# The order of DMA issues on SyncE around the first attention: keys and values in pieces among the stores, second query weights ahead of the last stores

## The chip, the cores and the metric

The kernel runs on one core of a Trainium2 chip. The metric is the device time of one execution in microseconds (us). The core has five engines that run side by side and wait for each other through semaphores: TensorE (PE; its weight loads are PEld), VectorE (DVE), ScalarE (ACT), GpSimd (POOL) and SyncE (SP), which here issues every DMA.

## The reference, cut to what matters

Two layers, each a cross attention and a feed-forward part, with a layer norm ahead of each and a residual behind it, on `x` of 4 batches x 256 tokens x 512. The context has 64 tokens per batch.

```
x = x + L0_xattn(layernorm(x), ctx)   # 32 heads of 128, 4 key/value heads; keys from ctx and x itself
x = x + L0_ffn(layernorm(x))          # a linear map and 8 low-rank experts, the best 2 taken
x = x + L1_xattn(layernorm(x), ctx)   # 32 heads of 128, 8 key/value heads; keys from ctx alone
x = x + L1_ffn(layernorm(x))          # gate, up and down of width 1792
```

The change lies in the first attention: `q = xn Wq`, `k = [x; ctx] Wk`, `v = [x; ctx] Wv`, softmax of `q k / sqrt(128)` over 320 keys, times `v`, times `Wo`.

## The kernel before, in words

**Precision.** Each matrix product is made of three matmuls: every operand is split into a high part and a low part (the rest), and high x high, low x high and high x low are summed. So each weight and each intermediate goes through a copy (the high part, on ScalarE or GpSimd) and a subtraction (the low part, on VectorE or GpSimd).

**The first stage: key and value blocks.** The keys and values of both attentions come from 12 chunks of weights (`chunks`, each 128 x 1024) in 48 blocks (`kv_blocks`, numbers n = 0 to 47, `NB` = 48). One block is one accumulator of 128 x 256 or 128 x 512. Blocks 0 to 17 hold keys (those of the first attention end at 15), 18 to 27 the values of heads 0 and 1 of the first attention (chunk 5), 28 and 29 keys of the second (chunk 6), 30 to 39 the values of heads 2 and 3 of the first (chunk 7), 40 to 47 the values of the second (chunks 8 to 11). `N0` = 40, and `LATE` = `NB` - 4 = 44: the blocks 44 to 47 are made by TensorE among the first steps of the first attention (`late_block`).

A block goes through the engines like this. TensorE makes it in one of four accumulators in PSUM; block n waits until the value of block n - 4 has been taken out (`kv_block`). ScalarE copies it out (`kv_val`, lines 794 and 797, "the value") and writes the high part into one of four buffers of a ring (line 801, "the staging copy"); for n of 4 and more that waits until the store of block n - 4 has landed (`kv_stored[n % 4]`). VectorE writes the low part (line 1067). SP then stores the buffer in HBM (`store`, lines 426 to 447), since the blocks of all heads don't fit on the chip.

The weights come in chunks through a ring of three buffers: `chunk_in(c)` (line 399) is issued by SP at the first block of chunk c - 3, so chunk 9 at block 28, chunk 10 at block 30 and chunk 11 at block 40. ScalarE splits a chunk (line 779) in its own order behind a block given by `split_after`: chunk 9 behind block 30, chunk 11 behind block 42. ScalarE can't go on with block 31 before chunk 9 has landed.

**The first attention** has 64 steps (16 pairs of heads x 4 batches). It reads the keys and values of one head from HBM: `load_k(g, b)` (lines 460 to 464) is two DMAs, 256 KB of token keys and 64 KB of context keys; `load_v(hp, hh, b)` (lines 466 to 474) is three, 256 KB and twice 32 KB. The query weights of a pair of heads are two DMAs of 256 KB (`load_wq(p, j)`, line 454), the output weights one of 512 KB (`load_wo(p)`, line 458); each waits until the raw buffer has been split by GpSimd (lines 665 and 668 for the query weights, 675 and 677 for the output weights). GpSimd also normalizes the probabilities (lines 694 and 698), in one order written out by hand: the split of the next query weights stands ahead of the normalizations of a step.

**SP's order.** SP runs one list in order, and an instruction that waits holds all behind it. Its loop over n issues the chunk load that is due, then the store of block n, then, at n = 30, the first block of chunk 7, all keys and values of the first head in one go, and now and then two small stores of a bias row (line 521):

```
for n in range(NB):
    ...
    store(n)
    if c == 7:
        for r in range(4):
            sp.wait_ge(kv_stored[r], stored(blocks_through(5), r))
        for b in range(B):
            load_k(0, b)
            load_v(0, 0, b)
```

Here `c` is the chunk if block n is its first block, and `stored(m, r)` is the count that the stores of the blocks below m give to buffer r. Behind the loop SP loads the weights of the pairs 1 to 4 (`for dp in range(PPG)`, with `PPG` = 4), so the second query weights go out behind the store of block 47.

Of the kernel before, what the change touches and what calls it, by code (L numbers as in the profile page):

```python
# [26 lines left out]
B, L, D = 4, 256, 512  # L27
# [20 lines left out]
PPG = PAIRS // KV0  # L48
# [5 lines left out]
def wait(eng, sem, count):  # L54

    if isinstance(count, int) and count <= 0:
        return
    eng.wait_ge(sem, count)


def build(nc, x, ctxT, wq0, wk0, wv0, wo0, wbT, bb, rl, lbT, wq1T, bq, wkv1, bkv, wo1, bo,
          gateT, upT, downT, gs, us, ds, out):
    with ExitStack() as ctx:
# [3 lines left out]
        def sem(name):  # L67
            return ctx.enter_context(nc.semaphore(name))
# [158 lines left out]
        kv_stored = [sem(f"kv_stored{n}") for n in range(4)]  # L227
# [128 lines left out]
        def bias_group(n):  # L356

            c, kind, h, _, _ = kv_blocks[max(n - 3, 0)]
            return h if n >= 3 and kind == "kc" and chunks[c][0] == 1 else None


        kv_stores = [2 if kind == "vc" else 1 for _, kind, _, _, _ in kv_blocks]

        def stored(n, slot):

            return 16 * sum(k for m, k in enumerate(kv_stores[:n]) if m % 4 == slot)

        def starts(n):

            c = kv_blocks[n][0]  # L370
            return c if c not in [blk[0] for blk in kv_blocks[:n]] else None

        def blocks_through(c):

            return 1 + max(n for n, blk in enumerate(kv_blocks) if blk[0] == c)

        split_after = {4: 12, 5: 13, 6: 16, 7: 18, 8: 28, 9: 30, 10: 40, 11: 42}
        LATE = NB - 4
# [5 lines left out]
        def staged(n, w):  # L384

            return stage1[:, :, n % 4, 0:w] if n >= N0 else stage[:, :, n % 4, 0:w]
# [6 lines left out]
        def _(sp):  # L393
            def chunk_in(c):
                if c == 3:
                    sp.wait_ge(head_split, 4)
                if c >= 4:
                    sp.wait_ge(kvw_split, c - 3)
                sp.dma_start(kvw_raw[:, c % 3, :], kvw_src[c]).then_inc(kvw_in[c % 3], 16)
# [17 lines left out]
            def const_loads():  # L417
                for dst, src in ((gs_sb, gs), (us_sb, us)):
                    sp.dma_start(dst[:], src).then_inc(const_in, 16)
                for n, src in enumerate((bb, bo)):  # L420
                    sp.dma_start(bias_raw[n:n + 1], src.partition_broadcast(1)).then_inc(bias_in, 16)
                sp.dma_start(rl_raw[:], rl).then_inc(const_in, 16)
                for j in range(2):
                    sp.dma_start(wq_raw[:, j, :], wq0[j]).then_inc(a0.wq_in[j], 16)

            def store(n):

                c, kind, h, part, w = kv_blocks[n]
                y = chunks[c][0]
                sp.wait_ge(kv_split, n + 1)  # L430
                st, done = staged(n, w).bitcast(F32), kv_stored[n % 4]
                if kind == "kx":
                    sp.dma_start(kscr0[h, :, :, 2 * part:2 * part + 2, :].rearrange("p z b k -> p z (b k)"),
                                 st).then_inc(done, 16)
                elif kind == "kc":
                    dst = kcscr0[h] if y == 0 else kscr1[h]
                    sp.dma_start(dst.rearrange("p z b k -> p z (b k)"), st).then_inc(done, 16)
                elif kind == "vT":
                    sp.dma_start(vscr1[h].rearrange("p z b k -> p z (b k)"), st).then_inc(done, 16)
                elif kind == "vx":  # L440
                    sp.dma_start(vscr0[h // 2, :, part // TPB, part % TPB].rearrange("p z h d -> p z (h d)"),
                                 st).then_inc(done, 16)
                else:
                    for half in range(2):
                        sp.dma_start(vcscr0[h // 2, :, 2 * part + half].rearrange("p z h d -> p z (h d)"),
                                     st[S2 * half:S2 * half + S2]).then_inc(done, 16)
# [5 lines left out]
            def load_wq(p, j):  # L452
                wait(sp, a.wq_split[j], p)
                sp.dma_start(wq_raw[:, j, :], wq0[2 * p + j]).then_inc(a.wq_in[j], 16)

            def load_wo(p):
                wait(sp, a.wo_split, p)
                sp.dma_start(wo_raw[:], wo_rows[p]).then_inc(a.wo_in, 16)

            def load_k(g, b):  # L460

                wait(sp, a.scores, UNITS * (B * (PPG * g - 1) + b + 1) if not isinstance(g, int) or g else 0)
                sp.dma_start(K[:, :, b, 0:L].bitcast(F32), kscr0[g, :, :, b, :]).then_inc(a.k_in[b], 16)
                sp.dma_start(K[:, :, b, L:KEYS].bitcast(F32), kcscr0[g, :, :, b, :]).then_inc(a.k_in[b], 16)

            def load_v(hp, hh, b):

                g = 2 * hp + hh
                wait(sp, a.pv, B * (PPG * g - 1) + b + 1 if not isinstance(g, int) or g else 0)
                sp.dma_start(V[:, b, 0:KT - 1].rearrange("p t z d -> p (t z) d").bitcast(F32),  # L470
                             vscr0[hp, :, b, :, :, hh, :].rearrange("p t z d -> p (t z) d")).then_inc(a.v_in[b], 16)
                for z in range(2):
                    sp.dma_start(V[S2 * z:S2 * z + S2, b, KT - 1, 0, :].bitcast(F32),  # L473
                                 vcscr0[hp, :, b, z, hh, :]).then_inc(a.v_in[b], 16)
# [28 lines left out]
            for n in range(NB):  # L503
                c = starts(n)
                if c is not None and 1 <= c < len(chunks) - 3:
                    chunk_in(c + 3)
                if c == 4:
                    const_loads()
                    load_wo(0)
                store(n)  # L510
                if c == 7:
                    for r in range(4):
                        sp.wait_ge(kv_stored[r], stored(blocks_through(5), r))
                    for b in range(B):
                        load_k(0, b)
                        load_v(0, 0, b)
                g = bias_group(n)
                if g is not None:
                    sp.wait_ge(kb_split, g + 1)
                    for z in range(2):  # L520
                        sp.dma_start(kbscr[g, :, z].rearrange("b h k -> h b k"),
                                     kbst[0:GH, g % 2, z].bitcast(F32).rearrange("h (b k) -> h b k", b=B)
                                     ).then_inc(kb_stored[g % 2], 16)

            for r in range(4):
                sp.wait_ge(kv_stored[r], stored(N0, r))
            for dp in range(PPG):
                load_wq(dp + 1, 0)
                load_wq(dp + 1, 1)
                load_wo(dp + 1)  # L530
# [1321 lines left out]
```

## Time and profile before

| what | us |
|---|---|
| median of 3 runs | 1408.11 |
| lowest and highest run | 1405.65 and 1408.27 |
| the profiled execution, own time | 1408.36 |
| its span in the trace | 1406.2 |
| TensorE busy | 1351.0 |
| VectorE busy | 863.1 |
| ScalarE busy | 708.6 |
| GpSimd busy | 506.0 |

Times in the rows further down are microseconds from the start of the span. A row of the timeline gives start, duration, engine, source line, operation, tensors (out<-in) and, in brackets, how long the engine had stood idle before it and which instruction ended that. SPq is SP's own queue, where a row is an issue of a DMA; a row with "x5" is several instructions merged, the time between them included. The granted clock is given as a share of 2.4 GHz.

### The profile page before, as it was taken

Reading aid. Unit: us, or ns where it says so; the run is one execution under the profiler, and the core shown is the slowest. Engines: PE = TensorE matmul, PEld = TensorE weight load, DVE = VectorE, ACT = ScalarE, POOL = GpSimd, SP = SyncE. Lnnn points to the kernel's source line nnn. Section 1 sums busy time; section 2 is a strip of 40 time slices with the busy share of each in tenths; the row PEclk is TensorE's granted clock in tenths of the full one; section 3 lists DMA queues with packets and bytes.
Section 4 is the critical chain, followed back from the end, with each engine's and each line's share of the span. In section 5 each row is a group of like instructions: output and inputs, shape, how many; then the busy total and the mean of one; then the engine's idle time right before and its main releaser. Section 6 shows DMA issues by size and latency. Waiting matters only on the chain.

```text
span 1406.2 us, 25138 instructions
## 1 busy us (share of the span) xinstructions
PE 1351.0 (96%) x7480; PEld 1178.7 (84%) x7480; DVE 863.1 (61%) x1826; ACT 708.6 (50%) x1929; POOL 506.0 (36%) x797
## 2 busy tenths in 40 slices
PE   6978999999999999999999898999999989999998
PEld 6877888888888888888888687999999967888886
DVE  6434666666666666666666766777777785335333
ACT  5555545445455454454545325766766653333332
POOL 2103554455544545545444105555555310001001
PEclk9999999999999999999999999999999998999999
DMA  6683000121012111121000203222222012332331
GB/s 220 237 255 116 31 29 26 52 67 30 22 39 69 34 30 30 45 73 32 25 4 1 76 1 120 80 70 79 79 79 79 19 60 68 101 100 90 98 104 67
DMA packets 79910, 99.68 MB, mean 71 GB/s; under 512 B 15410, under 2 KB 46194, under 8 KB 79732
## 3 DMA queue, kind: packets, MB, share of 16 engines
q1 hardware_dynamic: 79860, 99.05, 22.6%
q8 instruction: 26, 0.43, 0.1%
q14 instruction: 24, 0.20, 0.0%
HBM read 82.18 MB, written 16.84 MB: 70 GB/s over the span
## 4 chain that ended last, share of the span: by engine, by line
PE 90%; DVE 3%; DMA 2%; ACT 2%; SPq 1%; issue 1%; POOL 0%; POOLq 0%; ACTq 0%; DVEq 0%
PE bank L1428 27%; PE bank L1430 26%; PE bank L1429 26%; PE bank L1540 6%; PE bank L1574 1%; PE bank L1575 1%; DMA vscr<-arena 1%; PE bank L1693 1%; PE bank L1467 1%; DVE xn L1098 1%; DVE xnT_lo L1105 1%; PE bank L1686 0%; DMA prob<-wk 0%; DVE arena L1067 0%; SPq L473 0%
## 5 line engine op out<-in xcount | busy, mean ns | idle before, releaser
L1428 PE MATMUL bank<-arena 128*128 128x320 f32 (+2 forms) x952 | 344.1, 361 | 12.0 <-POOL prob L698 5.4
L1430 PE MATMUL bank<-arena 128*128 128x320 f32 (+2 forms) x952 | 338.8, 356 | 0.0
L1429 PE MATMUL bank<-arena 128*128 128x320 f32 (+2 forms) x952 | 337.7, 355 | 0.0
L1166 DVE TENSOR_REDUCE negmax<-bank 128x1 f32<-128x320 f32 x256 | 125.6, 491 | 221.8 <-PE bank L1430 221.8
L879 ACT ACTIVATE arena<-bank 128x384 fp32r<-128x384 f32 x256 | 125.7, 491 | 247.1 <-PE bank L1540 246.8
L1428 PEld LDWEIGHTS bank<-arena 128*128 128x128 f32 x952 | 180.0, 189 | 46.0 <-issue 12.8
L1428 PE MATMUL bank<-xnT_hi,arena 128*128 128x512 f32 x512 | 212.1, 414 | 2.9 <-DVE xnT_lo L1105 2.9
L1429 PEld LDWEIGHTS bank<-arena 128*128 128x128 f32 x952 | 180.3, 189 | 32.2
L1430 PE MATMUL bank<-xnT_lo,arena 128*128 128x512 f32 x512 | 201.9, 394 | 0.0
L1429 PE MATMUL bank<-xnT_hi,arena 128*128 128x512 f32 x512 | 201.7, 394 | 0.0
L1430 PEld LDWEIGHTS bank<-arena 128*128 128x128 f32 x952 | 179.9, 189 | 23.5
L694 POOL TENSOR_SCALAR prob<-prob,rinv 128x64 f32<-128x64 f32 x256 | 81.3, 318 | 326.0 <-DVE rinv L1197 326.0
L1189 DVE TENSOR_TENSOR arena<-bank,arena 128x384 fp32r<-128x384 f32 x256 | 140.7, 550 | 24.5 <-ACT arena L879 24.5
L698 POOL TENSOR_SCALAR prob<-prob,rinv 128x320 f32<-128x320 f32 x256 | 136.6, 534 | 43.3 <-POOL prob L694 43.3
L887 ACT ACTIVATE prob<-bank,negmax 128x320 f32<-128x320 f32 x256 | 134.0, 523 | 2.2 <-DVE negmax L1166 2.0
L1540 PE MATMUL bank<-ident,prob 128*128 128x128 f32 x768 | 125.3, 272 | 0.0
L1428 PE MATMUL bank<-arena,xnT_hi 128*128 128x256 f32 (+1 forms) x384 | 113.1, 295 | 3.2 <-DVE arena L1338 1.4
L1430 PEld LDWEIGHTS bank<-xnT_lo,arena 128*128 128x128 f32 x512 | 96.9, 189 | 21.1
L1428 PEld LDWEIGHTS bank<-xnT_hi,arena 128*128 128x128 f32 x512 | 97.3, 190 | 18.6 <-DVE xnT_lo L1105 3.1
L1430 PE MATMUL bank<-arena,xnT_hi 128*128 128x256 f32 (+1 forms) x384 | 112.6, 293 | 0.0
L1429 PE MATMUL bank<-arena,xnT_lo 128*128 128x256 f32 (+1 forms) x384 | 112.6, 293 | 0.0
L1429 PEld LDWEIGHTS bank<-xnT_hi,arena 128*128 128x128 f32 x512 | 97.6, 191 | 16.2
(150 smaller groups left out, 2440.8 us busy)
## 6 DMA issues: line engine op xcount, KB each, us to landing
wo_raw<-wo SPq DMA_DIRECT2D x24, 512.0 KB, 3.6
wq_raw<-wq SPq DMA_DIRECT2D x32, 256.0 KB, 2.7
wq_raw<-wq1T SPq DMA_DIRECT2D x32, 256.0 KB, 2.7
prob<-gateT SPq DMA_DIRECT2D x28, 256.0 KB, 2.8
prob<-upT SPq DMA_DIRECT2D x28, 256.0 KB, 3.5
wo_raw<-downT SPq DMA_DIRECT2D x28, 256.0 KB, 2.6
vscr<-arena SPq DMA_DIRECT2D x24, 256.0 KB, 2.5
arena<-kscr SPq DMA_DIRECT2D x24, 256.0 KB, 3.2
```

The costliest lines, as they stand in the source:

```text
L694: pool.tensor_scalar(prob[:, r, keys:keys + S2], prob[:, r, keys - S2:keys], rinv[:, r, 0:1], 1.0, ALU.mult, ALU.mult).then_inc(a.norm, 1)
L698: pool.tensor_scalar(prob[:, r, 0:keys], prob[:, r, 0:keys], rinv[:, r, 0:1], 1.0, ALU.mult, ALU.mult).then_inc(a.norm, 1)
L879: act.activation(PT[:, 0, (k - 3) % 2, 0:nkt, u * P:(u + 1) * P], psT[u % 2][:, 0:nkt * P].rearrange("p (t q) -> p t q", t=nkt), ACT.Copy) ...
L887: act.activation(prob[:, r, 0:keys], psS[u % 2][:, 0:keys], ACT.Exp, bias=negmax[:, r, 0:1], accum_out=rowsum[:, r, 0:1]).then_inc(a.exp, 1)
L1098: dve.tensor_scalar(xn[:, tt % 4, :], xres[:, tt, :], mv[:, tt, 0:1], rstd[:, tt:tt + 1], ALU.subtract, ALU.mult).then_inc(ln_xn, 1)
L1105: dve.tensor_tensor(xnT_lo[:, :, tt * P:(tt + 1) * P], psLN[q][tt][:].rearrange("p (d t) -> p d t", d=DT), xnT_hi[:, :, tt * P:(tt + 1) * ...
L1166: dve.tensor_reduce(negmax[:, r, 0:1], psS[u % 2][:, 0:keys], AX, ALU.max, negate=True).then_inc(a.negmax, 1)
L1189: dve.tensor_tensor(PT[:, 1, (k - 3) % 2, 0:nkt, cols], psT[u % 2][:, 0:nkt * P].rearrange("p (t q) -> p t q", t=nkt), PT[:, 0, (k - 3) % ...
L1428: pe.matmul(dst, wT[0], mv_[0], start=first, stop=False)
L1429: pe.matmul(dst, wT[1], mv_[0], start=False, stop=False)
L1430: return pe.matmul(dst, wT[0], mv_[1], start=False, stop=last)
L1540: last = pe.transpose(psT[u % 2][:, kt * P:(kt + 1) * P], prob[:, r, kt * P:(kt + 1) * P], ident[:])
```

## The change

In SP's loop over the blocks, the keys of the first head are loaded in four pieces, one batch each, behind the stores of blocks 20, 22, 24 and 26, and the values in four pieces behind the stores of blocks 31, 34, 37 and 40. Ahead of the first key piece SP waits for the stores of the blocks up to the last one of chunk 1 (blocks 0 to 11), ahead of the first value piece for the blocks 0 to 27. The second query weights (pair 1) are loaded ahead of the store of block 44, the second output weights behind the store of block 45; the loop behind starts at pair 2. Every load, store and wait of the other engines stays.

```
                 if c == 4:
                     const_loads()
                     load_wo(0)
+                if n == LATE:
+                    load_wq(1, 0)
+                    load_wq(1, 1)
                 store(n)
-                if c == 7:
-                    for r in range(4):
-                        sp.wait_ge(kv_stored[r], stored(blocks_through(5), r))
-                    for b in range(B):
-                        load_k(0, b)
-                        load_v(0, 0, b)
+                if n == LATE + 1:
+                    load_wo(1)
+                if n in (20, 22, 24, 26):
+                    if n == 20:
+                        for r in range(4):
+                            sp.wait_ge(kv_stored[r], stored(blocks_through(1), r))
+                    load_k(0, n // 2 - 10)
+                if n in (31, 34, 37, 40):
+                    if n == 31:
+                        for r in range(4):
+                            sp.wait_ge(kv_stored[r], stored(blocks_through(5), r))
+                    load_v(0, 0, n // 3 - 10)
                 g = bias_group(n)
...
             for r in range(4):
                 sp.wait_ge(kv_stored[r], stored(N0, r))
-            for dp in range(PPG):
+            for dp in range(1, PPG):
                 load_wq(dp + 1, 0)
                 load_wq(dp + 1, 1)
                 load_wo(dp + 1)
```

## Rows read from the trace of the kernel before

**Rows 1.** The page, chain that ended last, shares of the span by engine.

```profile
PE 90%; DVE 3%; DMA 2%; ACT 2%; SPq 1%; issue 1%; POOL 0%; POOLq 0%; ACTq 0%; DVEq 0%
```

**Rows 2.** Busy time by stretch: length, engines (count), granted clock, DMA share, GB/s.

```profile
90.00:100.00 10.00, 3.42 (x25) 3.24 (x24) 0.71 (x2) 1.38 (x4) 0.00 (x0) 0.82 0.78 229
130.00:135.00 5.00, 1.13 (x4) 1.11 (x5) 0.00 (x0) 0.00 (x0) 3.82 (x7) 0.55 0.62 207
```

**Rows 3.** Timeline of TensorE around the first gap: blocks 35, 39, 40, then first scores.

```profile
85.10 0.28 PE L1428 MATMUL bank<-arena,xnT_hi 128*128 128x256 f32 x1
...
92.18 0.28 PE L1430 MATMUL bank<-arena,cT_hi 128*128 128x256 f32 x1
99.05 0.55 PE L1428 MATMUL bank<-cT_hi,arena 128*128 128x256 f32 x1 [6.58 <-ACT kv_val L797]
...
103.23 0.28 PE L1429 MATMUL bank<-cT_hi,arena 128*128 128x256 f32 x1
...
115.06 0.31 PE L1428 MATMUL bank<-arena 128*128 128x320 f32 x1
```

**Rows 4.** Timeline of ScalarE: split of chunk 9, value 31, staging copy 35.

```profile
83.24 1.06 ACT L779 ACTIVATE arena<-prob 128x1024 fp32r<-128x1024 f32 x1 [3.48 <-DMA prob<-wkv]
84.20 0.37 ACT L797 ACTIVATE kv_val<-bank 128x256 f32<-128x256 f32 x1
...
98.21 0.42 ACT L801 ACTIVATE arena<-kv_val 128x256 fp32r<-128x256 f32 x1 [9.63 <-DMA vscr<-arena]
```

**Rows 5.** Timeline of SP, DMA issues from block 20's bias row to the second query weights.

```profile
70.30 0.62 SPq L521 DMA_DIRECT2D kbscr<-arena  x2
72.06 3.52 SPq L441 DMA_DIRECT2D vscr<-arena  x5
76.14 2.62 SPq L445 DMA_DIRECT2D vcscr<-arena  x4
78.80 0.59 SPq L399 DMA_DIRECT2D prob<-wkv  x1
...
82.87 0.59 SPq L463 DMA_DIRECT2D arena<-kscr  x1
...
84.30 0.59 SPq L470 DMA_DIRECT2D arena<-vscr  x1
...
86.13 0.60 SPq L463 DMA_DIRECT2D arena<-kscr  x1
...
95.54 0.59 SPq L441 DMA_DIRECT2D vscr<-arena  x1
...
104.70 0.60 SPq L399 DMA_DIRECT2D prob<-wkv  x1
105.35 22.18 SPq L439 DMA_DIRECT2D vscr<-arena  x8
127.71 0.96 SPq L454 DMA_DIRECT2D wq_raw<-wq  x2
```

**Rows 6.** Timeline of TensorE around the second gap.

```profile
127.98 0.49 PE L1540 MATMUL bank<-ident,prob 128*128 128x128 f32 x3
133.87 0.60 PE L1428 MATMUL bank<-arena 128*128 128x320 f32 x1 [5.40 <-POOL prob L698]
...
137.71 0.31 PE L1428 MATMUL bank<-arena 128*128 128x320 f32 x1
```

**Rows 7.** Timeline of GpSimd: split of the second query weights.

```profile
130.66 0.62 POOL L665 TENSOR_SCALAR arena<-wq_raw 128x512 fp32r<-128x512 f32 x1 [6.07 <-DMA wq_raw<-wq]
```

**Rows 8.** Timeline of SP, the issue of one value store by itself.

```profile
75.21 0.36 SPq L441 DMA_DIRECT2D vscr<-arena  x1
```

**Rows 9.** Timeline of VectorE: low half of the first queries.

```profile
111.83 0.68 DVE L1175 TENSOR_TENSOR arena<-bank,arena 128x512 fp32r<-128x512 f32 x1
```

**Rows 10.** DMA issues of 63.65 to 64.2 and 72.6 to 73.4: us to landing.

```profile
vscr<-arena SPq DMA_DIRECT2D x1, 256.0 KB, 8.3
...
vscr<-arena SPq DMA_DIRECT2D x1, 256.0 KB, 2.2
```

## The prediction

> **What bounds the kernel now.** I read the chain that ended last first: TensorE is nine tenths of it, so time is won only where TensorE stands still or runs slowly [rows 1]. The table by stretch then shows two such places at the start: 90 to 100 us, where TensorE works 3.42 of 10 us, and 130 to 135 us, where it works 1.13 of 5; in both the granted clock is down, 0.82 and 0.55 on the mean, towards the lower of its two levels, 1.2 GHz [rows 2]. Both places come from the order in which SP issues DMAs.
>
> First gap. TensorE's last matmul of block 39 starts at 92.18 and takes 0.28, so it is done at 92.46; block 40 starts at 99.05, released by ScalarE's value of block 36 [rows 3]. ScalarE was itself held: its staging copy of block 35 waited 9.63 us for a store [rows 4], the store of block 31, which has to leave the buffer of the ring of four first. That store left SP only at 95.54, because from 82.87 to 95.54 SP issued the 20 loads of keys and values in one lump [rows 5]. 12.67 us of issue sat in front of a store whose block had its value at 84.20 + 0.37 = 84.57 [rows 4].
>
> Second gap. TensorE ends its transposes at 127.98 + 0.49 = 128.47 and starts again at 133.87, released by GpSimd's normalized probabilities [rows 6]. GpSimd runs in order and stood 6.07 us at the split of the second query weights, waiting for their load [rows 7]. SP issued that load at 127.71, right behind the store of block 47: the eight stores 40 to 47 fill 105.35 to 127.53, at some half a microsecond of issue each, the rest waiting [rows 5].
>
> **The change part by part, costed against the profiled execution** (span 1406.2 us, own time 1408.36 us, 0.25 us above the median of the three runs).
>
> *The lump goes.* Idle time of the first gap: 99.05 - 92.46 = 6.59 us. The clock adds to it: behind the gap 19 starts take 99.05 to 103.23, 4.18 us, while the 59 starts from 85.10 to 92.18 take 0.12 us each at the full clock [rows 3], so 19 would take 2.28. The loss is 1.90 us, and the place is worth 6.59 + 1.90 = 8.49 us.
>
> *Four key pieces go between stores 20 to 27.* A value piece takes SP 86.13 - 84.30 = 1.83 us; 12.67 / 4 - 1.83 leaves 1.34 for a key piece (82.87 to 84.30 is the first, 1.43) [rows 5]. Four are 5.36 us. SP has idle time there: 70.92 to 72.06 is 1.14 us; the five stores of 3.52 us are issued in about 0.36 each [rows 8], so 1.72 us is waiting; up to 76.14 another 0.56. Together 3.42, so if every idle moment could be filled SP would be 1.9 us late at 78.80, and if none, 5.4. Stepping store by store (a store goes when it is ready and SP is free) the pieces behind stores 22 and 24 fill the holes and the one behind store 26 doesn't, since stores 26 and 27 are bound by SP's issue already: I take 2.5 us, near the lower end.
>
> What is queued there is the load of weight chunk 9, issued at 78.80, for which ScalarE waits 3.48 us in order until 83.24 (4.44 us from issue to use) [rows 4, 5]. Behind it stands the value of block 31, done at 84.57, and block 35 on TensorE, which starts at 85.10, needs that: a slack of 0.53 [rows 3, 4]. So a new stall of 2.5 - 0.5 = 2.0 us. Its ends are 1.4 and 4.9 by SP's time; and nothing, if the chunk lands sooner by as much, because the lump no longer shares the DMA engines with it.
>
> *Four value pieces go behind stores 31, 34, 37 and 40.* Three of them, 5.5 us, come ahead of chunk 11. From store 31 to chunk 11 SP now takes 104.70 - 95.54 = 9.16 us [rows 5]; with 5.5 that is 14.7. Store 31 goes no earlier than value 31, 84.57 + 2.5 = 87.1, so chunk 11 is issued near 101.8. From that issue to the end of the low half of the first queries it is now 111.83 + 0.68 - 104.70 = 7.81 us [rows 5, 9]; so the first scores can start near 109.6. TensorE would be there at 115.06 - 8.49 + 2.0 = 108.6 [rows 3]. A further stall of 1.0 us. Its ends are nothing, as the 9.16 us hold waits that can shrink, and 4.9, if chunk 11 lands 3.9 later (8.3 against 4.4, below). The stores 32 to 39 are covered by the ring and by four accumulators in PSUM: eight blocks at 12 x 0.12 = 1.44 us, 11.5 us in all. If that cover went, the third rival is what happens.
>
> *The waits ahead of the pieces* are for stores that landed long before; the waits of the weight loads are for the splits of the first weights, which stand in GpSimd's order ahead of its first normalizations. I put them at nothing.
>
> *The second query weights go ahead of store 44, the output weights behind store 45.* The three DMAs, about 1.4 us of issue, take the place of waiting: SP waits most of the 22.18 us of these stores [rows 5], and what is queued behind, stores 44 to 47, has that slack. GpSimd could split 6.07 us sooner, at 130.66 - 6.07 = 124.59; from there to TensorE's start it took 133.87 - 130.66 = 3.21 us [rows 6, 7], so the results are there at 127.80, before TensorE asks at 128.47. The gap is worth 133.87 - 128.47 = 5.40 us of idle time and the slow clock behind it: 133.87 to 137.71 is 3.84 us [rows 6], of which the share of the first place, 1.90 / 4.18, is 1.7. Together 7.1 us. The ends are 5.4, if the clock falls here for another reason, and 7.1. What is late next is the load after these, whose wait is for a split now done earlier too; nothing.
>
> *The sum.* -8.5 + 2.0 + 1.0 - 7.1 = -12.6 us; 1408.36 - 12.6 = 1395.8 us. All later work keeps its order, so the shift lasts to the end.
>
> **The rivals.** *Both places close and nothing takes their place:* -8.5 - 7.1 = -15.6, 1392.8 us. For it: the DMA engines get rid of the lump just where chunk 9 and the stores compete with it, and SP has 3.4 us of holes. Against it: the slack of 0.53 us at block 35.
>
> *The first place is given back:* the pieces stand in the DMA rings ahead of stores and chunks. The trace shows how much that can do: a store issued at 63.7 behind other loads landed after 8.3 us, one issued near 73 after 2.2 [rows 10]. If chunk 9 lands 3.9 us later (8.3 against 4.44), the stall at block 35 is 2.0 + 3.9 = 5.9 us, long enough that the clock falls as it does in the gap of 5.4, for 1.9 more; with the 1.0 of the tail, -8.5 + 5.9 + 1.9 + 1.0 - 7.1 = -6.8, 1401.6 us. The Trainium skill, in "DMA: Bandwidth & Descriptors", section "Queues, rings and completion order", says that the semaphore of a DMA is raised by a write that lands only after every earlier write of the same DMA engine; by that rule a store behind a key piece reports late by the whole of the piece, and the trace agrees as far as the 8.3 against 2.2 us go. Against it: the store near 73 us found the rings empty enough to land in 2.2 us, so there is room for a piece there, and a piece is 320 KB where the store of 8.3 us stood behind several loads.
>
> *Slower:* the pieces keep the rings full from block 20 to block 39, and every store lands as late as the slow one. A buffer of the ring then comes round in 8.3 us of landing and an estimated 1.8 of two copies (0.42 each [rows 4]) and SP's turn, 10.1 us for four blocks, 2.53 us a block; the 19 blocks 21 to 39 take 48.0 us where their stores now take 104.70 - 72.06 = 32.6 [rows 5]. That is 15.4 more, less 7.1: 8.3 slower, 1416.7 us. It decides where 19 blocks exceed 32.6 + 7.1 = 39.7 us, 8.4 us for a round, a mean landing of 6.6 us. Against it: such a landing is seen behind a backlog only.
>
> *The change does nothing:* the pieces still go out late because waits ahead of them release late. Then 1408.4 us. Against it: GpSimd's 6.07 us end with the load alone [rows 7], and the stores waited for are old.
>
> **How the numbers follow.** The forecast 0.55 (its own range 1394 to 1399), both places closed 0.19, the first given back 0.18, slower 0.05, nothing 0.03. Forecast and first rival hold 0.74, so the range has to reach the second: 1401.7 above; below, 1392.8 less about 1.3 for the spread of the runs shown, 1391.5. About 0.2% (2.8 us) is what a measurement of this kernel can tell from no change. Faster 0.55 + 0.19 + 0.18 = 0.92, same 0.03, slower 0.05.
>
> **What would show it.** Right: no wait over 3 us in front of block 40; SP's loads of keys and values in eight pieces; a TensorE wait of about 2 us at block 35 with ScalarE waiting for chunk 9 longer than 3.48 us; first scores near 109.6 us instead of 115.06; GpSimd's split of the second query weights not waiting for a DMA, and no wait of TensorE for it. Wrong: a wait of over 4 us on a store of the ring between blocks 28 and 43, the clock down again before 100 us, or a gap left between 120 and 130 us.

## The result and the profile after

The changed kernel takes 1399.31 us (median of 4 runs, 1398.17 to 1400.5) against 1408.19 for the kernel before in the same runs: a ratio of 0.9937, 95% interval 0.9923 to 0.9951, so 8.9 us or 0.6% less. The forecast was 12.6 us less, 1395.8 us. The profiled execution takes 1399.58 us, its span 1397.5. Line numbers behind the change are 9 higher than before.

TensorE's timeline answers to [rows 3]: the last matmul of block 34, block 35, then block 40, the first scores and, for [rows 6], scores behind the second place.

```profile
82.58 0.28 PE L1437 MATMUL bank<-arena,bqs 128*4 128x256 f32 x1 [0.68 <-DVE arena L1076]
...
85.69 0.28 PE L1439 MATMUL bank<-arena,xnT_hi 128*128 128x256 f32 x1
89.64 0.58 PE L1437 MATMUL bank<-arena,xnT_hi 128*128 128x256 f32 x1 [3.68 <-ACT kv_val L806]
...
93.14 0.28 PE L1438 MATMUL bank<-arena,xnT_lo 128*128 128x256 f32 x1
...
98.41 0.28 PE L1437 MATMUL bank<-cT_hi,arena 128*128 128x256 f32 x1
...
113.23 0.38 PE L1437 MATMUL bank<-arena 128*128 128x320 f32 x1 [0.24 <-DVE arena L1184]
...
128.73 0.30 PE L1437 MATMUL bank<-arena 128*128 128x320 f32 x1
```

The gap in front of block 40 is gone: it starts at 98.41 with no wait. In its place there is a gap of 3.68 us in front of block 35, which starts at 89.64 instead of 85.10, and a slow stretch behind that: 16 starts fill 89.64 to 93.14, 3.50 us where 16 x 0.12 = 1.92 are needed at the full clock. The table by stretch shows it too (length, busy time of PE, PEld, DVE, ACT and POOL with counts, granted clock, DMA share, GB/s):

```profile
80.00:90.00 10.00, 5.65 (x43) 5.11 (x44) 2.73 (x4) 3.56 (x9) 0.00 (x0) 0.98 0.89 256
90.00:100.00 10.00, 10.00 (x74) 10.00 (x74) 5.09 (x13) 5.64 (x16) 0.00 (x0) 0.85 0.70 210
120.00:130.00 10.00, 10.00 (x65) 9.10 (x64) 7.29 (x20) 7.28 (x21) 6.92 (x14) 1.00 0.22 73
130.00:135.00 5.00, 5.00 (x32) 4.47 (x30) 3.07 (x8) 3.29 (x11) 3.76 (x7) 1.00 0.22 56
```

Against [rows 2], the stretch 130 to 135 is full and at the full clock; the lost time sits in 80 to 90 now, and the granted clock is down in 90 to 100.

ScalarE, against [rows 4]: the staging copy of block 27, the copies for blocks 29 and 31 around the split of chunk 9.

```profile
78.21 0.42 ACT L810 ACTIVATE arena<-kv_val 128x256 fp32r<-128x256 f32 x1 [1.84 <-DMA vscr<-arena]
...
81.65 0.42 ACT L810 ACTIVATE arena<-kv_val 128x256 fp32r<-128x256 f32 x1 [0.90 <-DMA vscr<-arena]
...
88.26 1.06 ACT L788 ACTIVATE arena<-prob 128x1024 fp32r<-128x1024 f32 x1 [5.47 <-DMA prob<-wkv]
89.22 0.37 ACT L806 ACTIVATE kv_val<-bank 128x256 f32<-128x256 f32 x1
```

The wait for chunk 9 has grown from 3.48 to 5.47 us, and the split starts at 88.26 instead of 83.24. Ahead of it the ring of four buffers itself is late: the staging copies of blocks 27 and 29 wait 1.84 and 0.90 us for stores.

SP, against [rows 5], and GpSimd, against [rows 7]:

```profile
69.37 0.39 SPq L441 DMA_DIRECT2D vscr<-arena  x1
69.93 0.60 SPq L463 DMA_DIRECT2D arena<-kscr  x1
...
78.70 0.61 SPq L463 DMA_DIRECT2D arena<-kscr  x1
79.75 0.56 SPq L464 DMA_DIRECT2D arena<-kcscr  x1
80.37 2.00 SPq L445 DMA_DIRECT2D vcscr<-arena  x2
82.41 0.59 SPq L399 DMA_DIRECT2D prob<-wkv  x1
...
84.34 2.16 SPq L399 DMA_DIRECT2D prob<-wkv  x1
...
105.56 0.60 SPq L399 DMA_DIRECT2D prob<-wkv  x1
...
113.09 1.10 SPq L454 DMA_DIRECT2D wq_raw<-wq  x2
```

```profile
122.80 0.62 POOL L674 TENSOR_SCALAR arena<-wq_raw 128x512 fp32r<-128x512 f32 x1
```

Chunk 9 is issued at 82.41, 3.6 us later than before, and used 5.85 us after its issue instead of 4.44. The issue of chunk 10 took 2.16 us instead of 0.65. The query weights go out at 113.09 and GpSimd splits them at 122.80 without a wait. In the list of TensorE's waits up to 150 us, none is left behind the first scores.

The sum from rows: the first scores start at 113.23 instead of 115.06, 1.83 us sooner. That is -8.49 for the old gap, +4.54 for the later start of block 35 (with 0.68 at a bias row), +1.58 for the slow clock, and the +0.54 that is left. The span is 1406.2 - 1397.5 = 8.7 us shorter, so 6.9 us come behind the first scores. They come from the second place: the scores that start at 137.71 in the kernel before [rows 6] start at 128.73 now, 8.98 us sooner, 7.15 more than the first scores.

### The profile page after: what moved, and what is told of

Read it like the earlier page. It is cut to its first block, busy times and chain, and to the rows that moved or that the text cites. A ratio compares the mean times of both kernels' runs of the same rounds, so it can differ in the third digit from the quotient of the medians.

```text
span 1397.5 us, 25140 instructions
## 1 busy us (share of the span) xinstructions
PE 1348.6 (97%) x7480; PEld 1176.1 (84%) x7480; DVE 863.3 (62%) x1826; ACT 708.7 (51%) x1929; POOL 506.2 (36%) x797
## 4 chain that ended last, share of the span: by engine, by line
PE 90%; DVE 4%; DMA 2%; ACT 2%; SPq 1%; issue 1%; POOL 0%; POOLq 0%; ACTq 0%; DVEq 0%
PE bank L1437 26%; PE bank L1439 26%; PE bank L1438 26%; PE bank L1549 6%; PE bank L1583 1%; PE bank L1584 1%; PE bank L1702 1%; DMA vscr<-arena 1%; PE bank L1476 1%; DVE xn L1107 1%; DVE xnT_lo L1114 1%; DVE arena L1076 1%; PE bank L1695 1%; DMA kscr<-arena 0%; DMA prob<-wk 0%
```

## The experiments

All ratios are to the kernel before, run on the same chip. The cuts of code show each run's edit against the changed kernel; "..." stands for lines left out.

**The weights alone** (e1): the keys and values stay in one lump.

```
-                if n in (20, 22, 24, 26):
...
-                    load_k(0, n // 2 - 10)
-                if n in (31, 34, 37, 40):
...
-                    load_v(0, 0, n // 3 - 10)
+                if c == 7:
+                    for r in range(4):
+                        sp.wait_ge(kv_stored[r], stored(blocks_through(5), r))
+                    for b in range(B):
+                        load_k(0, b)
+                        load_v(0, 0, b)
```

> Only the second query and output weights are moved ahead; the keys and values stay in one lump behind block 30. Theory (the two gaps are independent, the second is worth its 5.4 us of idle time and 1.7 us of slow clock): 1408.2 - 7.1 = 1401.1 us, ratio 0.995; the first gap stays at 6.6 us in front of block 40, and no wait of TensorE before step 4. Rival (the weights' load only exposes the next wait): 1404 us or more, with a new wait of TensorE between 125 and 140 us.

Measured: 1400.11 us, ratio 0.9953 (0.9941 to 0.9965). Waits of TensorE from 40 to 150 us (in total, times, longest):

```profile
PE bank L1433 <- ACT kv_val L802: 8.0, 3, 6.9
```

The only waits left are the first gap and two short ones ahead of it. The second part of the change is worth 5 to 8 us by itself; its term was 7.1.

**The pieces alone** (e2): the weights stay behind the last store.

```
-                if n == LATE:
-                    load_wq(1, 0)
-                    load_wq(1, 1)
...
-                if n == LATE + 1:
-                    load_wo(1)
...
-            for dp in range(1, PPG):
+            for dp in range(PPG):
```

> Only the keys and values go out in pieces; the weights stay behind the last store. Theory (the pieces close the gap of 6.6 us and its slow clock, 8.5 us, and open a new one in front of block 35, 4.5 us and 1.6 to 1.9 us of slow clock): 1408.2 - 1.8 = 1406.4 us, ratio 0.9987; the gap of 5.4 us in front of step 4 stays. Rival (the pieces alone are worth what the prediction said, 5.5 us, and the rest of the loss comes from the weights among the last stores): 1402.7 us.

Measured: 1407.48 us, ratio 0.9995 (0.9981 to 1.0009) in 12 runs between 1403.19 and 1410.36. The pieces, in the places that the change gives them, are worth nothing that this measurement can tell; the 5.5 us that the forecast gives them (8.5 - 2.0 - 1.0) lie outside the interval. The profiled execution is the fastest of the twelve; TensorE's waits in it:

```profile
87.42 0.39 PE L1432 MATMUL bank<-arena,xnT_hi 128*128 128x256 f32 x1 [2.85 <-ACT kv_val L801]
...
108.58 0.39 PE L1432 MATMUL bank<-cT_hi,arena 128*128 128x256 f32 x1 [1.01 <-ACT kv_val L798]
...
129.46 0.61 PE L1432 MATMUL bank<-arena 128*128 128x320 f32 x1 [5.46 <-POOL prob L702]
```

The stall in front of block 35 is there, 2.85 us, but here the clock stayed up behind it (1.00 in 90 to 100 us), where it fell behind 3.68 us in the profile of the change.

**Chunk 9 ahead of the pieces** (e3).

```
-                if c is not None and 1 <= c < len(chunks) - 3:
+                if c is not None and 1 <= c < len(chunks) - 3 and c != 6:
                     chunk_in(c + 3)
...
+                if n == 20:
+                    chunk_in(9)
                 if n in (20, 22, 24, 26):
```

> The whole change, and the load of chunk 9 is issued behind the store of block 20, ahead of the first key piece, instead of at block 28. Theory (the new stall in front of block 35 is the late issue of chunk 9 behind the key pieces): the stall of 3.7 us and the slow clock behind it go, 6 us: 1393.3 us, ratio 0.9894. Rival (the DMA engines are full with the pieces wherever the chunk stands, so that the stores of blocks 21 to 27 land later instead and ScalarE waits for them): the stall moves to an earlier block and 1397 to 1399 us are left.

Measured: 1394.48 us, ratio 0.9908 (0.9894 to 0.9923). ScalarE's split of chunk 9 finds it landed, and TensorE's longest wait after 75 us is 1.34:

```profile
84.78 1.04 ACT L790 ACTIVATE arena<-prob 128x1024 fp32r<-128x1024 f32 x1
```

```profile
82.65 0.28 PE L1439 MATMUL bank<-arena,bqs 128*4 128x256 f32 x1 [1.34 <-DVE arena L1078]
...
108.83 0.39 PE L1439 MATMUL bank<-cT_hi,arena 128*128 128x256 f32 x1 [0.82 <-ACT kv_val L805]
```

So it is chunk 9 that stalls block 35. The rival is right in a small part: the ring's own lateness shows as 1.34 us at the bias row behind block 32, where the change has 0.68.

**The pieces later** (e4): keys where the change has the values, values behind them.

```
-                if n in (20, 22, 24, 26):
+                if n in (31, 34, 37, 40):
...
-                    load_k(0, n // 2 - 10)
+                    load_k(0, n // 3 - 10)
-                if n in (31, 34, 37, 40):
+                if n in (41, 42, 43, 45):
...
-                    load_v(0, 0, n // 3 - 10)
+                    load_v(0, 0, min(n - 41, 3))
```

> The whole change, but the key pieces go behind the stores of blocks 31, 34, 37 and 40 and the value pieces behind 41, 42, 43 and 45, so that nothing is added between blocks 20 and 30. Theory: chunk 9 is back at its time of the kernel before, no stall at block 35, no slow clock; three key pieces (4 us) ahead of chunk 11 cost up to 1 us: 1393 to 1394 us, ratio 0.9895. Rival (the ring can't take any piece between blocks 31 and 40 without a stall, or the values come too late for their first use at step 4): 1397 us or more, with a wait of TensorE for a store, or on keys or values, after 95 us.

Measured: 1390.94 us, ratio 0.9877 (0.9863 to 0.9892): faster than both kernels, 17.3 us below the kernel before, 8.4 below the change, and less than the 1393 to 1394 expected. From 40 to 150 us TensorE has one wait, 0.6 us long, so three key pieces ahead of chunk 11 cost it no wait that shows:

```profile
PE bank L1437 <- ACT kv_val L806: 0.6, 1, 0.6
```

**Issues or bytes** (e5, e6, e8). Why is chunk 9 late: because SP spends its time on issuing the pieces, or because their bytes stand in the rings, the queues of the DMA engines, ahead of it? e5 issues every key piece as four DMAs instead of two (`K[:, z, b, ...]` for z = 0 and 1, and TensorE's waits for keys ask for 32 more). e6 leaves only the 256 KB part of a piece in the stretch, e8 only the 64 KB part:

```
# e6 (e8 with the two DMAs exchanged)
                 if n in (20, 22, 24, 26):
...
-                    load_k(0, n // 2 - 10)
+                    b = n // 2 - 10
+                    sp.dma_start(K[:, :, b, 0:L].bitcast(F32), kscr0[0, :, :, b, :]).then_inc(a0.k_in[b], 16)
+                if n in (32, 35, 38, 41):
+                    b = n // 3 - 10
+                    sp.dma_start(K[:, :, b, L:KEYS].bitcast(F32), kcscr0[0, :, :, b, :]).then_inc(a0.k_in[b], 16)
```

> The whole change, with each key piece in four DMAs instead of two (high and low parts apart): the same bytes and packets, four more issues of about 0.6 us between blocks 20 and 22, and so on, 9.6 us of issue instead of 4.8 for the four pieces. Theory (SP's time of issue makes chunk 9 late): chunk 9 goes out some 4 to 5 us later than with the change, near 87 us, the stall in front of block 35 grows from 3.7 to about 8 us, 1403 to 1404 us. Rival (the bytes in the rings make it late): the stall stays near 3.7 us and the time near 1399.3 us.

> The whole change, but of each key piece only the DMA of 256 KB goes behind blocks 20, 22, 24 and 26; the one of 64 KB goes behind blocks 32, 35, 38 and 41. Four fifths of the bytes stay in the stretch, half of the issues leave it. Theory (issue): chunk 9 goes out about 2.4 us earlier than with the change, the stall in front of block 35 falls from 3.7 to 1.3 us and the clock stays up: 1399.3 - 2.4 - 1.7 = 1395.2 us. Rival (bytes): a fifth of the effect at most, 1398 to 1399 us.

> The reverse of the run before: of each key piece only the DMA of 64 KB (context keys) goes behind blocks 20, 22, 24 and 26, and the one of 256 KB behind blocks 32, 35, 38 and 41. A fifth of the bytes and half of the issues stay in the stretch. Measured from ScalarE's split of chunk 7 to that of chunk 9: 21.4 us without pieces there, 25.6 to 26.7 with whole pieces, 24.2 with the 256 KB parts alone. Theory (the bytes in the rings set it): 22 to 22.5 us, hardly any stall in front of block 35. Rival (the number of DMAs or of their packets sets it, which is the same for both parts): 24 us, as with the 256 KB parts. The total holds a later stall for chunk 11, as four more DMAs come ahead of it: 1396 to 1398 us either way.

ScalarE's splits of chunk 7 and of chunk 9 in e4, e5, e6 and e8:

```profile
64.00 1.06 ACT L788 ACTIVATE arena<-prob 128x1024 fp32r<-128x1024 f32 x1 [1.82 <-DMA prob<-wv]
...
85.28 1.06 ACT L788 ACTIVATE arena<-prob 128x1024 fp32r<-128x1024 f32 x1 [3.27 <-DMA prob<-wkv]
```

```profile
61.35 1.06 ACT L791 ACTIVATE arena<-prob 128x1024 fp32r<-128x1024 f32 x1 [2.00 <-DMA prob<-wv]
...
88.40 1.06 ACT L791 ACTIVATE arena<-prob 128x1024 fp32r<-128x1024 f32 x1 [5.35 <-DMA prob<-wkv]
```

```profile
63.36 1.06 ACT L792 ACTIVATE arena<-prob 128x1024 fp32r<-128x1024 f32 x1 [1.92 <-DMA prob<-wv]
...
87.55 1.06 ACT L792 ACTIVATE arena<-prob 128x1024 fp32r<-128x1024 f32 x1 [3.76 <-DMA prob<-wkv]
```

```profile
63.48 1.06 ACT L792 ACTIVATE arena<-prob 128x1024 fp32r<-128x1024 f32 x1 [2.13 <-DMA prob<-wv]
...
85.20 1.06 ACT L792 ACTIVATE arena<-prob 128x1024 fp32r<-128x1024 f32 x1 [3.33 <-DMA prob<-wkv]
```

SP's store of block 20, behind which the first piece goes, and its issue of chunk 9, in the kernel before, e4, e5, e6 and e8:

```profile
69.53 0.39 SPq L441 DMA_DIRECT2D vscr<-arena  x1
```

```profile
71.51 0.39 SPq L441 DMA_DIRECT2D vscr<-arena  x1
...
81.05 0.60 SPq L399 DMA_DIRECT2D prob<-wkv  x1
```

```profile
69.12 0.39 SPq L441 DMA_DIRECT2D vscr<-arena  x1
...
83.63 1.50 SPq L399 DMA_DIRECT2D prob<-wkv  x1
```

```profile
71.17 0.39 SPq L441 DMA_DIRECT2D vscr<-arena  x1
...
82.24 0.59 SPq L399 DMA_DIRECT2D prob<-wkv  x1
```

```profile
70.36 0.39 SPq L441 DMA_DIRECT2D vscr<-arena  x1
...
81.13 0.59 SPq L399 DMA_DIRECT2D prob<-wkv  x1
```

TensorE's waits in front of block 35 in e5 and in e6:

```profile
89.78 0.39 PE L1440 MATMUL bank<-arena,xnT_hi 128*128 128x256 f32 x1 [3.94 <-ACT kv_val L809]
```

```profile
88.93 0.39 PE L1441 MATMUL bank<-arena,xnT_hi 128*128 128x256 f32 x1 [1.65 <-ACT kv_val L810]
```

| run | DMAs of keys in the stretch | MB | store 20 to issue of chunk 9, us | issue to split 9, us | split 7 to split 9, us | wait at block 35, us | time, us | ratio, 95% interval |
|---|---|---|---|---|---|---|---|---|
| before | 0 | 0 | 9.3 | 4.4 | 21.5 | none | 1408.19 | |
| e4 | 0 | 0 | 9.5 | 4.2 | 21.3 | none | 1390.94 | 0.9863 to 0.9892 |
| e8 | 4 | 0.25 | 10.8 | 4.1 | 21.7 | none | 1397.72 | 0.9898 to 0.9942 |
| e6 | 4 | 1.0 | 11.1 | 5.3 | 24.2 | 1.65 | 1397.51 | 0.9903 to 0.9936 |
| e2 | 8 | 1.25 | 12.3 | 5.4 | 25.6 | 2.85 | 1407.48 | 0.9981 to 1.0009 |
| the change | 8 | 1.25 | 13.0 | 5.9 | 26.7 | 3.68 | 1399.31 | 0.9923 to 0.9951 |
| e5 | 16 | 1.25 | 14.5 | 4.8 | 27.1 | 3.94 | 1398.49 | 0.9918 to 0.9952 |

Chunk 9's delay has two parts. Without pieces, in four profiles (the kernel before, e1, e4, e7), chunk 9 is issued 9.1 to 9.5 us behind store 20 and used 4.2 to 4.4 us after that.

The issue goes with the number of DMAs ahead of it: against the kernel before it is 1.5 to 1.8 us later with 4 DMAs, 3.1 to 3.8 with 8 and 5.2 with 16. e8 and e6, with four times the bytes in e6, differ by 0.3 only. The way from issue to use grows with the bytes: in e8 it is as short as without pieces, and in e6, with as many DMAs, it is 1.2 us longer. So neither theory holds alone.

The expectations say the same. By the split of chunk 7 to that of chunk 9, e8 and e6 come out as foretold for the bytes, 21.7 and 24.2 us. But e6 misses what it expected of the bytes (a fifth of the effect at most): the wait at block 35 fell from 3.68 to 1.65 us, near the 1.3 of the theory of issue. e5 misses what the theory of issue expected, a stall of about 8 us, and yet doesn't refute it, since its 16 DMAs took 7.07 us of SP where the change's eight took 4.68: half of what was to be added. Chunk 9 went out 1.2 us later there, at 83.63, and was used at 88.40, as with the change at 88.26. That this later issue cost nothing fits bytes that were still being moved ahead of it, but isn't shown: each row is from one execution, and e2 and the change, with the same order in this stretch, differ by 1.1 us from split to split.

The totals of e6 and e8 don't rank with the stretch. Three of their four moved DMAs come ahead of chunk 11 instead; ScalarE waits 4.66 and 4.70 us for that chunk, with the change 3.35, and late block 45 waits behind it: 2.86 us in e6, 2.65 in e8.

```profile
111.06 0.39 PE L1441 MATMUL bank<-cT_hi,arena 128*128 128x256 f32 x1 [2.65 <-ACT kv_val L807]
```

**The lump in another place** (e7): all 20 loads in one lump, behind block 41.

```
-                if n in (20, 22, 24, 26):
...
-                    load_k(0, n // 2 - 10)
-                if n in (31, 34, 37, 40):
...
-                    load_v(0, 0, n // 3 - 10)
+                if n == 41:
+                    for r in range(4):
+                        sp.wait_ge(kv_stored[r], stored(blocks_through(5), r))
+                    for b in range(B):
+                        load_k(0, b)
+                        load_v(0, 0, b)
```

> The weights ahead as in the change, and all keys and values in one lump as before the change, but behind the store of block 41 instead of 30. Theory (a lump costs nothing where the ring has no store waiting behind it, and the keys of each batch are needed one step after another): the first gap is gone, but the keys of the first batch land some 4 us after the store of block 41 and the stores of blocks 42 and 43 wait 12.7 us, so that TensorE waits 2 to 5 us near the first scores: 1394 to 1397 us. Rival (pieces are needed as such, a lump costs its 12.7 us anywhere): 1400 us or more.

Measured: 1394.25 us, ratio 0.9896 (0.988 to 0.9913). TensorE's one long wait near the first steps is 2.65 us; ScalarE stood in front of it for a store that the lump had held back:

```profile
114.41 0.61 PE L1433 MATMUL bank<-arena 128*128 128x320 f32 x1 [2.65 <-ACT prob L892]
```

```profile
113.23 0.42 ACT L806 ACTIVATE arena<-kv_val 128x256 fp32r<-128x256 f32 x1 [3.23 <-DMA vscr<-arena]
```

A lump behind block 41 is 5 us faster than pieces that begin at block 20: here the place counts for more than the pieces. e4's late pieces are 3.3 us below this late lump, but the two intervals overlap, so that pieces beat a lump in a late place isn't shown.

## Why the prediction was right in its direction and too high in its gain

*The lump goes (-8.5):* held. Nothing waits in front of block 40 any more, and e4, which puts nothing between blocks 20 and 30, is 17.3 us faster; the 15.6 of the first rival lie in its interval of 15.2 to 19.3 us.

*The key pieces (+2.0):* this step failed. The place and the mechanism were named, chunk 9 behind the pieces and block 35 behind chunk 9, and e3 bears them out, but the term was mis-sized: block 35 starts 4.54 us later, and behind it come 1.58 of slow clock, which the forecast had left to its rival. Chunk 9 was used 5.02 us later (88.26 against 83.24) where the forecast took 2.5. Of these, 3.61 are its later issue. The holes in SP's time were to hide 2.9 of 5.4 us of issue; they hid 1.1 of 4.68. The other 1.41 are its longer way from issue to use, 5.85 us instead of 4.44, which the forecast left as it was; e6 against e8 shows that the bytes ahead make it longer. The landing of 8.3 against 2.2 us [rows 10] gave a warning of this, which served for the rivals alone; the 3.9 us that they took from it were too many.

The rule quoted there from the Trainium skill ("DMA: Bandwidth & Descriptors", section "Queues, rings and completion order"), that a semaphore is raised only after the earlier writes of the same DMA engine, would make stores report late behind a piece. The trace agrees in direction: the store of block 23, issued at 74.31 behind a key piece, landed after 3.8 us, where the stores near that place in the kernel before took 2.2 to 2.3. It doesn't show whether the order of the writes or the shared bandwidth did it.

*The value pieces (+1.0):* 0.54 us are left for it with the change, and in e2 and e3, where block 35 is less late, late block 45 waits 1.01 and 0.82 us behind chunk 11, with 0.24 more at the first scores. The size is near the term; no run moves the value pieces alone.

*The weights (-7.1):* held; 7.15 us by the scores behind the second place, 6.9 by the spans, and 5 to 8 us by e1 alone.

*The sum:* -8.5 + 4.5 + 1.6 + 0.5 - 6.9 = -8.8, against -12.6 forecast. The result lies between the forecast and the rival in which the first place is given back (1401.6), 3.5 us from the one and 2.3 from the other, and just outside the forecast's own 1394 to 1399; the stated range holds it because it reaches to that rival. One of the signs named for being wrong came true, the clock down again before 100 us (0.85 in 90 to 100), and the first scores start at 113.23 instead of near 109.6. In e2's runs the pieces gave back all of the first place that can be measured. These twelve runs spread over 7 us and the 17 of the kernel before beside them over 9; why is open, as only one of the twelve was profiled.

## What to carry to other kernels

Cutting a lump of transfers into pieces wins nothing by itself: look what stands behind each piece, in the issuing queue and in the rings, and price it twice, by the issue time and by the bytes that it puts ahead of the transfer that an in-order engine waits for next. Don't count on holes in the issuing engine's time to hide it: here they hid 1.1 of 4.68 us. Where the stretch before is full, try a transfer as late as its first use allows: here the same loads, five to fourteen blocks later, were worth 8.4 us more. Keys and values were moved together there, so what each is worth by itself isn't shown.

## What the runs showed that was not expected

The Trainium skill ("DMA: Bandwidth & Descriptors", section "Rules for kernel authors") advises to issue a DMA early and to wait on its semaphore late. In this kernel the measurement goes the other way: the change, with keys issued from 69.9 us on and values behind block 31, takes 8.4 us more than e4, which issues both later (1399.31 against 1390.94), although TensorE waited for keys in neither. What is needed sooner, chunk 9, stood behind the early loads.

The clock did not go by the length of the stall alone. It fell behind 3.68 us with the change (0.70 in 90 to 95 us), behind 2.86 us in e6 (0.77 in 110 to 115) and behind 2.65 us in e7 (0.73 in 115 to 120), and stayed up behind 2.85 us in e2 and 2.65 us in e8. What decided it is open.

The DMAs of half the size were issued faster: in e5 a part of 128 KB took 0.32 to 0.59 us of SP's queue, where one of 256 KB took 0.53 to 0.61 with the change, so that 16 DMAs delayed the issue of chunk 9 by 1.2 us only (83.63 against 82.41) where 4 to 5 had been expected.
